# Attention rounds: the first layer norm one round further ahead, a new order on all engines, and the row of maxima sent from ScalarE's queue

### What does this kernel compute?

```python
def _layernorm(x, axis=-1, eps=1e-05):
    m = jnp.mean(x, axis=axis, keepdims=True)
    v = jnp.var(x, axis=axis, keepdims=True)
    return (x - m) / jnp.sqrt(v + eps)

def _L0_attn_ref(x, W_qkv, b_qkv, W_o, b_o):
    qkv = x @ W_qkv.T + b_qkv
    ...
    scores = jnp.einsum('bhqd,bhkd->bhqk', Q, K) / np.sqrt(D_HEAD)
    causal = jnp.triu(jnp.full((t, t), -jnp.inf, dtype=scores.dtype), k=1)
    attn = jax.nn.softmax(scores + causal, axis=-1)
    O = jnp.einsum('bhqk,bhkd->bhqd', attn, V)
    O = O.transpose(0, 2, 1, 3).reshape(b, t, d)
    return O @ W_o.T + b_o

    x = x + _L0_attn_ref(_layernorm(x, axis=-1), ...)
    x = x + _L0_ffn_ref(_layernorm(x, axis=-1), ...)
    x = x + _L1_attn_ref(_layernorm(x, axis=-1), ...)
    x = x + _L1_ffn_ref(_layernorm(x, axis=-1), ...)
```

### Which lines change?

A new lag N = 4 takes over the first layer norm's statistics, its normalisation and the addition of the output bias to X, which were at A = 3, so that they run one round ahead of the transposes and projections. The pipeline begins one round earlier. ScalarE's queue, not SyncE's, issues the transfer of the row of maxima (`send_shift`). The programs of all engines and the list `SIDE` have a new order; on SyncE the store of xn2T stands ahead of the loads of the stacks.

```diff
@@ -121,10 +121,10 @@
     table_out = env.table0_out
 
 
-    A, L, B, C, E, R = 3, 2, 1, 0, -1, -2
-    FIRST, LAST = -A, NB - R
+    N, A, L, B, C, E, R = 4, 3, 2, 1, 0, -1, -2
+    FIRST, LAST = -N, NB - R
     LOOP0 = 4
-    LOOPS = (NB - A - LOOP0) // NBUF
+    LOOPS = (NB - N - LOOP0) // NBUF
 
     def iterations(eng, body):
         for it in range(FIRST, LOOP0):
@@ -160,8 +160,8 @@
             eng.wait_ge(s, value)
 
 
-    SIDE = [("shift1", C), ("v", B), ("x2T", R), ("oT", E), ("logits", R),
-            ("onT", E), ("x1T", A), ("shift0", B), ("qk", A), ("proj", E)]
+    SIDE = [("x1T", A), ("shift1", C), ("v", B), ("x2T", R), ("oT", E),
+            ("logits", R), ("onT", E), ("proj", E), ("qk", A), ("shift0", B)]
 
     def side_use(j, c, name):
 
@@ -201,18 +201,6 @@
 
 
     def sync_program(sp):
-        def send_shift(j, c, lag, half):
-            if not on(j, c, lag):
-                return
-
-            b, p, n = seq(j, c, lag)
-            heads = slice(half * HALF, (half + 1) * HALF)
-            side_data(sp, j, c, f"shift{half}")
-            sp.dma_start(Qs[p][SHIFT_ROW:SHIFT_ROW + 1, heads, :].rearrange("p h t -> p (h t)"),
-                         shiftT[:, half, :]).then_inc(shift_in[half][p], 16)
-
-
-
         wait_alone(sp, env.consts, env.CONSTS)
         for i in range(NBUF):
             for which, stack in enumerate((Ks[i], Qs[i])):
@@ -221,8 +209,10 @@
                              ).then_inc(masks_in, 16)
 
         def iteration(j, c):
-            if on(j, c, C):
-                send_shift(j, c, C, 1)
+            if on(j, c, R):
+                b, p, n = seq(j, c, R)
+                side_data(sp, j, c, "x2T")
+                sp.dma_start(xT[:, bass.ds(b * T, T)], xn2T[:, :]).then_inc(xT_out, 16)
             if on(j, c, L):
                 b, p, n = seq(j, c, L)
                 wait_alone(sp, parts_out[p], 48 * n + 48)
@@ -241,12 +231,6 @@
                                  [q_from:q_from + rows.stop - rows.start, :]).then_inc(stack_in[p], 16)
                 sp.dma_start(Qs[p][SHIFT_ROW:SHIFT_ROW + 1, :, :].rearrange("p h t -> p (h t)"),
                              w.zeros_bf[:, :]).then_inc(stack_in[p], 16)
-            if on(j, c, B):
-                send_shift(j, c, B, 0)
-            if on(j, c, R):
-                b, p, n = seq(j, c, R)
-                side_data(sp, j, c, "x2T")
-                sp.dma_start(xT[:, bass.ds(b * T, T)], xn2T[:, :]).then_inc(xT_out, 16)
             if on(j, c, R):
                 b, p, n = seq(j, c, R)
                 wait_alone(sp, score_done, b + 1)
@@ -437,37 +421,37 @@
             last.then_inc(filled, 1)
 
         def iteration(j, c):
+            transpose_norm1(j, c)
+            transpose_shift(j, c, C, 1)
             scores(j, c, 0)
             shifted_scores(j, c, 0)
             scores(j, c, 1)
-            transpose_shift(j, c, C, 1)
+            project_values(j, c)
             shifted_scores(j, c, 1)
-            project_values(j, c)
             scores(j, c, 2)
             shifted_scores(j, c, 2)
+            transpose_norm2(j, c)
+            weigh(j, c, E, 3)
             scores(j, c, 3)
             shifted_scores(j, c, 3)
-            weigh(j, c, E, 3)
             scores(j, c, 4)
-            transpose_norm2(j, c)
+            transpose_outputs(j, c)
+            router(j, c)
             shifted_scores(j, c, 4)
             scores(j, c, 5)
-            transpose_outputs(j, c)
-            router(j, c)
             shifted_scores(j, c, 5)
+            transpose_weighed(j, c)
             scores(j, c, 6)
-            weigh(j, c, C, 0)
-            transpose_weighed(j, c)
-            transpose_norm1(j, c)
             shifted_scores(j, c, 6)
             scores(j, c, 7)
             shifted_scores(j, c, 7)
+            scores(j, c, 8)
+            project_outputs(j, c)
+            shifted_scores(j, c, 8)
+            project_queries_keys(j, c)
             transpose_shift(j, c, B, 0)
-            project_queries_keys(j, c)
-            scores(j, c, 8)
-            shifted_scores(j, c, 8)
-            project_outputs(j, c)
             scores(j, c, 9)
+            weigh(j, c, C, 0)
             shifted_scores(j, c, 9)
             scores(j, c, 10)
             weigh(j, c, C, 1)
@@ -492,6 +476,16 @@
                 wait_alone(act, shift_in[half][pp], 16 * pn + 16)
             nc.scalar.activation(shiftT[:, half, :], src[0:H, 0:P], ACT.Copy).then_inc(drained, 1)
 
+        def send_shift(j, c, lag, half):
+            if not on(j, c, lag):
+                return
+
+            b, p, n = seq(j, c, lag)
+            side_data(act, j, c, f"shift{half}")
+            heads = slice(half * HALF, (half + 1) * HALF)
+            act.dma_start(Qs[p][SHIFT_ROW:SHIFT_ROW + 1, heads, :].rearrange("p h t -> p (h t)"),
+                          shiftT[:, half, :]).then_inc(shift_in[half][p], 16)
+
         def copy_outputs(j, c, lag, g):
             if not on(j, c, lag):
                 return
@@ -551,23 +545,25 @@
                                  bias=w.bk[:, 0:1]).then_inc(drained, 1)
 
         def iteration(j, c):
+            copy_norm1(j, c)
             exponentials(j, c, 0)
+            copy_shift(j, c, C, 1)
             exponentials(j, c, 1)
+            copy_norm2(j, c)
+            send_shift(j, c, C, 1)
+            copy_outputs(j, c, E, 1)
             exponentials(j, c, 2)
-            copy_shift(j, c, C, 1)
-            copy_outputs(j, c, E, 1)
-            copy_norm2(j, c)
             exponentials(j, c, 3)
             exponentials(j, c, 4)
             exponentials(j, c, 5)
             copy_weighed(j, c)
-            copy_norm1(j, c)
+            score_decay(j, c)
             exponentials(j, c, 6)
+            exponentials(j, c, 7)
+            exponentials(j, c, 8)
             copy_shift(j, c, B, 0)
-            exponentials(j, c, 7)
-            score_decay(j, c)
             copy_queries_keys(j, c)
-            exponentials(j, c, 8)
+            send_shift(j, c, B, 0)
             exponentials(j, c, 9)
             copy_outputs(j, c, C, 0)
             exponentials(j, c, 10)
@@ -602,18 +598,18 @@
                                     by_pair(w.bv), ALU.add).then_inc(drained, 1)
 
         def stats1(j, c):
-            if not on(j, c, A):
-                return
-            b, p, n = seq(j, c, A)
-            env.x_wait(dve, j, c + A)
+            if not on(j, c, N):
+                return
+            b, p, n = seq(j, c, N)
+            env.x_wait(dve, j, c + N)
             wait_alone(dve, ln1_stat, 4 * b)
             for t in range(TPB):
                 nc.vector.bn_stats(ln_stats[:, 0, t, :], X[:, 2 * b + t, :]).then_inc(ln1_stat, 1)
 
         def mean1(j, c):
-            if not on(j, c, A):
-                return
-            b, p, n = seq(j, c, A)
+            if not on(j, c, N):
+                return
+            b, p, n = seq(j, c, N)
             wait_alone(dve, ln1_stat, 4 * b + 2)
             wait_alone(dve, ln1_rstd, b)
             for t in range(TPB):
@@ -630,12 +626,12 @@
                                     ).then_inc(ln2_out, 1)
 
         def norm1(j, c, t):
-            if not on(j, c, A):
-                return
-            b, p, n = seq(j, c, A)
+            if not on(j, c, N):
+                return
+            b, p, n = seq(j, c, N)
             dve.wait_ge(ln1_rstd, b + 1)
-            if on(j, c, A - 1):
-                side_full(dve, j, c - 1, "x1T")
+            if on(j, c, A):
+                side_full(dve, j, c, "x1T")
             nc.vector.tensor_scalar(xn1[:, t, :], X[:, 2 * b + t, :], ln_mv[:, 0, t, 0:1],
                                     ln_rstd[:, 0, t:t + 1], ALU.subtract, ALU.mult
                                     ).then_inc(ln1_out, 1)
@@ -722,30 +718,30 @@
 
         def iteration(j, c):
             stats1(j, c)
+            norm2(j, c, 0)
+            norm2(j, c, 1)
+            add_value_bias(j, c)
             mean1(j, c)
             reduce_scores(j, c, 0)
-            norm2(j, c, 0)
             reduce_scores(j, c, 1)
-            add_value_bias(j, c)
-            norm2(j, c, 1)
             reduce_scores(j, c, 2)
             reduce_scores(j, c, 3)
-            norm1(j, c, 0)
             invert_sums(j, c)
-            norm1(j, c, 1)
             weighed(j, c)
-            keep_logits(j, c)
             reduce_scores(j, c, 4)
             reduce_scores(j, c, 5)
+            keep_logits(j, c)
             reduce_scores(j, c, 6)
-            reduce_scores(j, c, 7)
-            reduce_scores(j, c, 8)
+            norm1(j, c, 0)
             one_and_decay(j, c)
             add_residual(j, c)
             stats2(j, c)
             mean2(j, c)
+            reduce_scores(j, c, 7)
+            reduce_scores(j, c, 8)
+            score(j, c)
             reduce_scores(j, c, 9)
-            score(j, c)
+            norm1(j, c, 1)
             reduce_scores(j, c, 10)
             reduce_scores(j, c, 11)
         iterations(dve, iteration)
```

(10 more changed lines are left out.)

### Where does the old version spend its time?

One profiled execution on the slowest core, in us unless ns is written; L12 is line 12 of the kernel. 1 busy time (PEld: TensorE's weight loads), 2 busy tenths in 40 slices (PEclk: granted clock), 3 DMA queues, 4 the chain that ended last, 5 costly groups with the idle time before them and its releaser, 6 DMA issues. The chain is left out here.

```text
span 1461.8 us, 33326 instructions
## 1 busy us (share of the span) xinstructions
PE 1170.8 (80%) x9398; PEld 890.7 (61%) x9399; DVE 950.7 (65%) x2795; ACT 593.4 (41%) x1399; POOL 727.6 (50%) x947
## 2 busy tenths in 40 slices
PE   1588888888888886898999878878883279999871
PEld 0467667667676663575666556667773177888640
DVE  3577777767777764772666437888675695777533
ACT  1256656556566653111444222445532105555310
POOL 4566676766677641002556356545211006555476
PEclk9989999989999998999999879988997558999996
DMA  9545545555555534300233311111000003335325
GB/s 204 128 118 128 129 112 134 132 121 125 128 121 123 133 80 160 119 0 15 68 86 77 58 29 30 30 30 29 16 17 28 15 1 69 75 79 69 64 52 156
DMA packets 120672, 120.28 MB, mean 82 GB/s; under 512 B 21024, under 2 KB 108544, under 8 KB 115616
## 3 DMA queue, kind: packets, MB, share of 16 engines
q1 hardware_dynamic: 111072, 99.58, 26.9%
q0 software_dynamic: 9536, 19.90, 7.5%
HBM read 72.37 MB, written 40.76 MB: 77 GB/s over the span
## 5 line engine op out<-in xcount | busy, mean ns | idle before, releaser
L719 DVE TENSOR_REDUCE neg_max<-s 128x2 f32<-128x512 f32 (+1 forms) x384 | 248.3, 679 | 95.2 <-PE s L303 95.0
L510 ACT ACTIVATE probs<-st 128x512 f32<-128x512 f32 x384 | 219.6, 595 | 125.0 <-PE st L326 122.5
L778 POOL TENSOR_SCALAR_AFFINE_SELECT probs<-probs 128x512 f32<-128x512 f32 x256 | 161.8, 637 | 134.5 <-ACT probs L510 133.3
L303 PE MATMUL s<-Ks,Qs 128*128 128x128 bf16 (+1 forms) x1536 | 162.8, 232 | 81.3 <-DMA Qs<-zeros_bf 80.2
L1237 POOL DMA_INDIRECT e_xs<-table,e_at x170 | 161.1, 948 | 133.3 <-DVE e_h L1349 61.7
L303 PEld LDWEIGHTS s<-Ks,Qs 128*128 128x128 bf16 (+1 forms) x1536 | 120.1, 104 | 109.4 <-issue 52.5
L1295 PE MATMUL e_gb<-e_gu,e_xsT 128*128 x522 | 181.2, 458 | 0.1
L326 PE MATMUL st<-Qs,Ks 73*128 73x256 bf16 (+1 forms) x1024 | 158.7, 260 | 3.5 <-DMA Qs<-shiftT 2.7
L1332 ACT ACTIVATE e_gate<-e_gb,e_xs 128x128 f32<-128x128 f32 (+1 forms) x261 | 94.3, 397 | 113.6 <-PE e_gb L1295 113.5
L1343 DVE COPY e_hT<-e_hb 128x256 f32<-128x256 f32 x170 | 72.1, 424 | 82.7 <-PE e_hb L1304 82.3
L349 PE MATMUL o<-probs,V 128*32 128x256 f32 (+1 forms) x2048 | 113.5, 341 | 3.2 <-POOL probs L778 2.2
(11 more groups left out here) (212 smaller groups left out, 2367.3 us busy)
## 6 DMA issues: line engine op xcount, KB each, us to landing
Ks<-k_parts SPq DMA_DIRECT2D x96, 192.0 KB
Qs<-q_parts SPq DMA_DIRECT2D x96, 192.0 KB
e_sorted_y<-e_ys SPq DMA_DIRECT2D x41, 256.0 KB, 2.2
k_parts<-parts SPq DMA_DIRECT2D x32, 192.0 KB, 2.1
q_parts<-parts SPq DMA_DIRECT2D x32, 192.0 KB, 2.4
table<-xn SPq DMA_DIRECT2D x32, 132.0 KB, 2.7
table<-xn SPq DMA_DIRECT2D x8, 528.0 KB, 4.0
q_parts<-parts SPq DMA_DIRECT2D x32, 128.0 KB, 2.3
```

What stands on the lines that cost most here:

```text
L303: last = nc.tensor.matmul(dst[:, at:at + P], Qs[p][rows, h0 + h, t * P:(t + 1) * P], Ks[p][rows, h0 + h, k * P:(k + 1) * P], start=(at == ...
L510: nc.scalar.activation(probs[g][:, part * 512:(part + 1) * 512], st_bank[i % ST_BANKS][:, :], ACT.Exp, scale=scale).then_inc(exp_done, 1)
L719: nc.vector.tensor_reduce(by_tile[:, t, h1:h1 + nh], s_bank[i % S_BANKS][:, 0:nh * (t + 1) * P].rearrange("p (h k) -> p h k", h=nh), AX.X, ...
L778: nc.gpsimd.affine_select(out=tile, in_=tile, compare_op=ALU.is_ge, fill=0.0, base=0, pattern=[[0, GH], [1, P]], channel_multiplier=-1).th ...
```

### What were the times without the change?

| what | value |
|---|---|
| time, median of 3 runs | 1467.29 us (1466.66 to 1469.71) |
| the profiled execution's own time | 1463.59 us |
| its span | 1461.8 us |
| PE busy | 1170.8 us (80%) |
| DVE busy | 950.7 us (65%) |
| ACT busy | 593.4 us (41%) |
| POOL busy | 727.6 us (50%) |
| mean granted clock of PE | 0.9 |

### Did it help?

Run time went down by 3.7%.

The kernel after takes 1414.04 us (1408.75 to 1414.30) against 1466.97 us (1462.02 to 1469.71) for the kernel before, run on the same chip: a ratio of 0.9634, 95% interval 0.9600 to 0.9669, or 53 us. That is outside the stated range of 1427 to 1468 us, on the fast side. Times here are medians over all executions, while the ratios leave out those in the slow state, so a median can lie above what its ratio gives. The profiled executions differ by 49.2 us of span (1461.8 and 1412.6).

The account below looks back on a forecast made before the run. The prediction took each attention round as bound by the stack loads plus the lead to their issue. From 1467 us it took 25 and added 2 for the first round, 1444, then said 1446 for new waits; range 1427 to 1468.

Parts of the forecast that it names:

- A round is the stack load, 9 to 9.7 us, plus the lead: Attention stage: one sequence's round, 15.7 us, is the Ks and Qs loads plus 5.4 or about 7 us before their issue.
- The splits go ahead of the last cuts: GpSimd: all four splits precede the last two cuts, so the store of the pieces comes some 2 to 3 us earlier.
- A lead of 5.0 us: Attention stage: round start to stack-load issue takes 5.0 us in all rounds, with xn2T ready 4.5 us in and stored first.
- Loads slower by 0.1 us or more: SyncE's stack loads: with the 128 KB store of xn2T ahead of them, they take 9.8 us.
- 0.9 us a round over 28 rounds, 25 us: Attention stage: rounds of 14.8 us against 15.7 save 25 us over some 28 rounds.
- 1 to 2 us for the added first round: Pipeline start: running the layer norm ahead adds a short first round, costing 1 to 2 us.
- 2 allowed for new waits: PE: part of the gain may meet new waits, so 1446 us was said instead of the sum of 1444.
- The queue of the row of maxima: SyncE: the loads, issued right behind the row of maxima 5.4 us into one round, leave it; no separate gain given.
- Strongest way to slower: Splits wait for the later projection, or VectorE's residual delays the maxima: lead 7 us and more, round 16.4, about 1487 us.

### Why was the prediction wrong?

The main cause of the 53 us is the place of the splits on GpSimd (the four operations that cut queries and keys into bf16 pieces), in an order of all engines in which they can start at once: they decide when the pieces of queries and keys are stored, and the loads of these pieces into the stacks Ks and Qs, which the next round's first scores need, wait for that store. With only GpSimd's splits, its last cuts and the second norm's deviation put back in the old order, the kernel took 1467.5 us (ratio 0.999 to the kernel before), the whole gain lost; with only the last split moved ahead in the kernel before, it took 1438.8 us, about half of the gain. In the prediction's sum the term that was mis-sized is the lead, the time from a round's first scores to the issue of the next stack loads: 5.0 us was forecast, and 4.4 us measured. Here is the prediction step by step.

- *A round is the stack load, 9 to 9.7 us, plus the lead from its first scores to the issue of the loads.* Held. Over 100 to 480 us the load part is 9.8 us before and after, the lead 6.0 and 4.4 us, the round 15.8 and 14.1 us. With the splits back, the lead is 6.2 us again.
- *The splits go ahead of the last cuts, and the store comes earlier.* Held. The four splits with what stands between them took GpSimd 6.6 us before and 4.0 after. The store came 0.3 us into one round and 3.3 us into the next; after, 0.75 us into the round that begins at 258.59 and in even steps of 13.8 us. (The prediction ties the late store to the last split at 261.70; that split belongs to the early store, at 263.10. The late one, at 281.06, follows the last split that ends at 280.84, which stood behind the same cuts.)
- *A lead of 5.0 us, because xn2T is ready some 4.5 us into the round, where the row of maxima had been, and its store goes ahead of the loads.* This is the step that failed. The lead is 4.2 us in the round that begins at 258.59 and 4.4 in the mean. There the store of xn2T, the transposed second norm, issues 2.9 us in and holds nothing; the loads wait for the landing of the pieces. The 4.5 us were read from a round that began right after PE had idled 3.6 us. The rows of the kernel before show what that does: the granted clock was 0.50 in the next two microseconds, which is 1.2 GHz, and the copy of the row of maxima came 4.15 us behind the first scores (262.76); in the next round, which began after 0.8 us of idle (277.77) at full clock, it came 2.6 us behind.

```profile
264.00:266.00 2.00, 2.00 (x15) 1.81 (x13) 1.20 (x4) 1.12 (x2) 0.37 (x1) 0.50 0.89 262
```

```profile
263.10 0.38 SPq L259 DMA_DIRECT2D k_parts<-parts  x1
...
266.91 0.25 ACT L493 ACTIVATE shiftT<-side 16x128 bf16<-16x128 f32 x1
...
277.77 0.40 PE L303 MATMUL s<-Ks,Qs 128*128 128x128 bf16 x4 [0.78 <-DMA Qs<-zeros_bf]
...
280.39 0.25 ACT L493 ACTIVATE shiftT<-side 16x128 bf16<-16x128 f32 x1
```

  The kernel after shows the forecast state too, in the two of its 27 rounds from 100 to 480 us that begin after a wait of over 2 us: at 440.36 after 2.20 us of idle, and at 472.07 after 3.15 us. There the granted clock of the first two microseconds was 0.54 and 0.50, xn2T's store issued 4.5 and 4.6 us in, right ahead of the loads, and the lead was 5.4 and 5.3 us. In the other 25 rounds that store came 2.7 to 3.6 us in. The first of the two, with the clock of its first two microseconds (third last number):

```profile
440.36:442.36 2.00, 2.00 (x14) 1.87 (x15) 0.80 (x2) 0.74 (x2) 0.73 (x2) 0.54 0.85 243
```

```profile
440.36 0.50 PE L287 MATMUL s<-Ks,Qs 128*128 128x128 bf16 x4 [2.20 <-DMA Qs<-zeros_bf]
...
444.89 0.56 SPq L215 DMA_DIRECT2D xT<-xn2T  x1
...
445.72 0.34 SPq L226 DMA_DIRECT2D Ks<-k_parts  x1
```

  The Trainium skill, page "TensorE: Matmul & The Clock Gate", section "What's actually happening", says that the default state is throttled at 1.2 GHz and that activity releases it; this trace agrees with its 0.50 after the wait. So a wait can lengthen the next lead: a late load idles PE, PE starts the round at half the clock, and the slow start delays what the loads may wait for. With the shorter waits the mean clock is 1.00 over 100 to 450 us (0.93 before), which is 2.3 of the 10.2 ns saved per matmul. The sum took the slow start of one round for all rounds, and left this out.
- *Loads slower by 0.1 us or more through the extra 128 KB ahead of them.* Missed by little: 9.8 us in both.
- *0.9 us a round over 28 rounds, 25 us; 1 to 2 us for the added first round.* The whole stage measures 1.43 us a round (15.28 to 13.85) over 31 rounds, 44.5 us; the same copy of the second norm starts at 92.8 us in both traces, so the added round costs nothing seen there. Another 4.7 us of the profiled difference lie behind that copy, where the programs are unchanged; over the eight traces, those of the experiments with them, that rest took 890.5 to 896.3 us, with no relation to the change that shows, and its cause is open. The forecast of 1446 us was 32 us too high: 19.5 us in the stage (44.5 against 25), 4.7 behind it, 2 for the first round, 2 allowed for new waits, and 3.8 by which the medians differ more than the profiled executions. The lead alone, 0.6 us over 28 rounds, is about 17 us of it, an estimate.
- *The queue of the row of maxima and the lag.* The prediction gave the queue no gain of its own, only 5.4 us of lead behind the row of maxima, and the lag 1 to 2 us of cost. With the row sent by SyncE again the changed kernel took 1411.4 us, and with the lag alone the kernel before took 1461.0 us at a ratio of 0.999: no gain from either.
- *Strongest way to slower: splits that wait for late data keep the lead at 7 us, 1487 us.* (A lead of 7 us and the forecast load of 9.8 make 16.8 us, not the 16.4 of the prediction.) It did not happen in the change, but something like it did elsewhere: with GpSimd's new order and the lag among the old orders of the other engines the kernel took 1476.1 us (1492.0 with ScalarE's queue as well). There the first split began 2.7 us behind queries and keys, where it is 0.4 us in the changed kernel. GpSimd had first to wait for an exponential that the old order of ScalarE puts behind queries and keys (the cut on it ended 1.25 us behind them), then 0.43 us for VectorE's statistics, and then to work out the deviation, about 1 us.

Open: which of TensorE's, ScalarE's and VectorE's new orders brings the half that the last split alone doesn't. With the last split alone moved ahead, PE waited 26.0 us for the cuts in 80 to 480 us, a wait that the changed kernel's trace doesn't list, so the missing half passes there at least in part. The traces point to ScalarE's exponential ahead of queries and keys, with VectorE's earlier residual and TensorE's later projection behind it, but no run changed them by themselves. What moves with the splits, the second norm's late deviation, held VectorE 2.07 us in a round of the kernel with the old order of the splits; no run parts the two, but by the traces the longer round lies wholly between the first split and the loads (10.2 us against 7.8). ScalarE's queue alone in the kernel before was not run either.

### What carries over to other kernels?

When a pipeline's round waits for a load, follow the load's issue back to the last operation that its data needs, and move that one ahead of work that only a later step reads; here one line was worth 26 us. Read leads from rounds at full clock: a time measured right after a stall contains the half clock that the change may take away (4.5 us against 2.9 us here). And don't transplant one engine's order alone: each place in it presumes when the other engines deliver, and GpSimd's new order among the old ones gave no gain (ratio 1.0035).

### What did the runs show of the hardware?

An idle stretch of 3.6 us on PE was followed by 2 us at a granted clock of 0.50, one of 3.15 us by 0.50 and one of 2.20 us by 0.54, while idle stretches of 0.53 and 0.78 us were followed by 1.00. With 46.7 us of waits for the stack loads in 80 to 480 us the mean clock of 100 to 450 us was 0.93, with 15.8 us of them it was 1.00. The store of 192 KB of pieces to DRAM took 2.1 us from issue to landing (median of 32), and from the first store's issue to the first load that reads them went 3.4 us in the rounds shown after. GpSimd needs 0.64 us for a cut of 128x512 fp32 and 1.15 us for the last split of the same size (rows of the kernel after). The Trainium skill, page "DMA: Bandwidth & Descriptors", section "Anatomy of one DMA — SWDGE (gpsimd) path", puts about 2.0 us of fixed cost on a transfer, mostly its completion; these transfers are issued by SyncE, on another path than the one it measures, and their 2.1 us are near that figure.
